# Last batch of a routed layer: its expert rows summed on TensorE by one-hot weights instead of by store and row fetch

**Trace summary.** The page is one execution under the profiler, slowest core; times in us unless marked ns, Lnnn a source line. Parts: engine busy times, 40 slices in busy tenths (PEclk is TensorE's granted clock), DMA queues, the critical chain, the costliest instruction groups (busy, mean ns, idle before and its releaser), DMA issues.

```text
span 657.6 us, 15540 instructions
## 1 busy us (share of the span) xinstructions
PE 572.5 (87%) x5117; PEld 430.4 (65%) x5166; DVE 408.9 (62%) x1135; ACT 401.5 (61%) x723; POOL 328.6 (50%) x441
## 2 busy tenths in 40 slices
...
GB/s 177 33 240 22 219 92 173 25 82 159 184 158 67 80 33 2 17 33 19 17 249 50 205 256 284 200 235 220 240 259 255 112 175 237 282 273 281 267 171 60
DMA packets 64734, 100.99 MB, mean 154 GB/s; under 512 B 9276, under 2 KB 50016, under 8 KB 64224
## 3 DMA queue, kind: packets, MB, share of 16 engines
...
q0 software_dynamic: 4096, 8.40, 4.0%
...
...
## 4 chain that ended last, share of the span: by engine, by line
PE 57%; DVE 20%; issue 10%; ACT 4%; DMA 4%; POOL 2%; SPq 2%; POOLq 0%; DVEq 0%; ACTq 0%
DVE negmax L1001 11%; PE banks L1386 10%; PE banks L1394 9%; PE banks L1307 9%; PE banks L1289 7%; PE banks L1228 5%; PE banks L1277 5%; PE banks L1369 4%; PE banks L1364 3%; PE banks L1279 3%; ACT probs L867 2%; DMA got<-ys,from_row 1%; PE banks L1247 1%; DMA wcur<-wtab 1%; ACT hblk L905 1%
## 5 line engine op out<-in xcount | busy, mean ns | idle before, releaser
L1001 DVE TENSOR_REDUCE negmax<-banks 128x2 f32<-128x768 f32 (+3 forms) x192 | 193.1, 1039 | 43.4 <-PE banks L1279 42.5
L867 ACT ACTIVATE probs<-banks 128x1024 f32<-128x1024 f32 (+2 forms) x192 | 157.0, 895 | 35.0 <-PE banks L1289 34.6
L743 POOL TENSOR_SCALAR_AFFINE_SELECT probs<-probs 128x512 f32<-128x512 f32 x128 | 79.5, 635 | 129.1 <-ACT probs L867 128.3
L905 ACT ACTIVATE hblk<-banks,wcur 128x128 f32<-128x128 f32 x340 | 95.3, 374 | 77.5 <-PE banks L1386 77.1
L1277 PE MATMUL banks<-kpad,qst 128*128 128x384 bf16 (+3 forms) x486 | 110.1, 299 | 12.3 <-issue 6.7
L767 POOL DMA_INDIRECT xs<-x2n,row x64 | 63.0, 984 | 95.4 <-DVE row L1085 70.5
L1386 PE MATMUL banks<-xblkT,wcur 128*128 128x128 f32 x680 | 94.9, 285 | 14.1 <-issue 9.2
L1386 PEld LDWEIGHTS banks<-xblkT,wcur 128*128 128x128 f32 x680 | 85.2, 196 | 22.0 <-issue 13.0
L1279 PE MATMUL banks<-future,identb 128*128 128x128 bf16 x512 | 96.1, 221 | 2.6 <-DVE negmax L1001 0.9
L1394 PE MATMUL banks<-wcur,hblk 128*128 128x128 f32 x680 | 91.9, 281 | 2.4 <-ACT hblk L905 1.9
L1289 PE MATMUL banks<-qmst,kpad 128*128 128x256 bf16 (+3 forms) x489 | 87.4, 298 | 7.1 <-DVE negmax L1001 2.7
...
## 6 DMA issues: line engine op xcount, KB each, us to landing
...
```

What stands on the lines that cost most here:

```text
L743: pool.affine_select(out=v, in_=v, compare_op=ALU.is_ge, fill=0.0, base=0, pattern=[[0, R], [1, P]], channel_multiplier=-1).then_inc(maske ...
L867: nc.scalar.activation(probs[:, g % 2, heads[0]:heads[-1] + 1, PCOL[tiles]:PCOL[tiles] + P * tiles], unit_view(PLACE["E", b, n], tiles), A ...
L905: ins = nc.scalar.activation(hblk[:, k % 3, q, :], one(PLACE["HB", g, s])[:, P * q:P * q + P], ACT.Gelu_apprx_tanh, bias=wcur[:, k % NW, 2 ...
L1001: dve.tensor_reduce(negmax[:, g, tiles - 1, heads[0]:heads[-1] + 1], unit_view(PLACE["M", b, n], tiles), AX.X, ALU.max, negate=True).then_ ...
```

**Timings so far.**

- time, median of 3 runs: 661.38 us (660.57 to 661.81)
- the profiled execution's own time: 659.27 us
- its span: 657.6 us
- PE busy: 572.5 us, 87%
- PEld busy: 430.4 us, 65%
- DVE busy: 408.9 us, 62%
- ACT busy: 401.5 us, 61%
- POOL busy: 328.6 us, 50%
- chain that ended last, by engine: PE 57%, DVE 20%, issue 10%, ACT 4%, DMA 4%, POOL 2%, SPq 2%

**Reference program.**

```python
x = x + attention(layernorm(x))        # x: 8 batches x 512 tokens x 128, 16 heads, causal
x = x + moe(layernorm(x))
def moe(x):                            # xf: 4096 tokens x 128, float32
    shared = gelu(xf @ Wfc_s + bfc_s) @ Wproj_s + bproj_s
    probs = softmax(xf @ Wr)                       # 8 experts
    topk_p, topk_i = top_k(probs, 2); topk_p /= sum(topk_p)
    for e in range(8):
        h = gelu(xf @ Wfc[e] + bfc[e]) @ Wproj[e] + bproj[e]
        routed += h * gate[:, e]                   # gate: topk_p at the two chosen experts, else 0
    return shared + routed
```

**Modification.** For batch 7, the only one of the last group, nothing is stored to and fetched from `ys`: 8 stores of pairs and 8 indirect DMAs (4 GA steps) go. In their place VectorE makes diagonal matrices of each token's compact row numbers and weights (DG), TensorE multiplies them by ones, which puts the numbers and weights of all 512 tokens on every partition (RB, four times four float32 products of 128x128), and ScalarE copies these out of PSUM (RE). For each of the 15 blocks VectorE compares the row numbers with those of the block, times the weights (SB, two instructions of 128x512), and TensorE multiplies the block's results by these matrices, 8 float32 products of 128x128, all adding into one PSUM bank (CM). At the end VectorE adds the bank to `acc` in two halves (CB). Groups 0 and 1 keep the old way. The order lists of all engines are new throughout: the steps are otherwise the same ones.

```diff
-        ys = [dram(f"ys{g}", (NBLK[g] * P, C)) for g in range(len(GROUPS))]
+        ys = [dram(f"ys{g}", (NBLK[g] * P, C)) for g in range(LAST)]
...
+        spare = probs[:, 0].rearrange("p r w -> p (r w)")
+        onesf = xn[:, 0, :]
+        token_rows = spare[:, 0:4 * T].rearrange("p (n t) -> p n t", n=4)
+        diagonals = spare[:, 4 * T:8 * T].rearrange("p (n i c) -> p n i c", n=4, i=NT)
+        sums = spare[:, 4 * T:4 * T + 2 * NSUM * T].rearrange("p (n k t) -> p n k t", n=NSUM, k=2)
...
+            def evacuate_rows(n):
+                act.wait_ge(spread_done, nth("RB", LASTB, n))
+                copy(token_rows[:, n, :], one(PLACE["RB", LASTB, n])).then_inc(token_rows_ready, 1)
...
+                if b == LASTB:
+                    dve.tensor_tensor(compact[:], row_f[:, b], from_f[:], ALU.subtract).then_inc(from_ready, 1)
+                    return
...
+            def spread_diagonals():
+
+                dve.wait_ge(from_ready, nth("SL", LASTB))
+                dve.wait_ge(pv_done, nth("PV", LASTB, 2))
+                dve.wait_ge(xn_turned, nth("T1", LASTB))
+                dve.memset(onesf, 1.0)
+                eye = ident[:].unsqueeze(1).to_broadcast([P, NT, P])
+                for k in range(2):
+                    dve.tensor_tensor(diagonals[:, k], eye, bc(compact[:, k], P), ALU.mult)
+                for k in range(2):
+                    ins = dve.tensor_tensor(diagonals[:, 2 + k], eye, bc(wtop[:, LASTB, :, k], P), ALU.mult)
+                ins.then_inc(diag_ready, 1)
+
+            def make_sums(s):
+
+                dve.wait_ge(token_rows_ready, after("RE", LASTB, range(4)))
+                if s >= NSUM:
+                    dve.wait_ge(summed, nth("CM", LAST, s - NSUM))
+                for k in range(2):
+                    ins = dve.scalar_tensor_tensor(sums[:, s % NSUM, k, :], token_rows[:, k, :], block_row[:, s:s + 1],
+                                                   token_rows[:, 2 + k, :], ALU.is_equal, ALU.mult)
+                ins.then_inc(sums_ready, 1)
+
+            def combine_summed(h):
+                dve.wait_ge(summed, nth("CM", LAST, NBLK[LAST] - 1))
+                dve.wait_ge(acc_ready, nth("SA", LASTB))
+                at = slice(NT // 2 * h, NT // 2 * h + NT // 2)
+                dve.tensor_tensor(acc[:, LASTB, at], one(PLACE["CM", LAST, 0]).rearrange("p (i c) -> p i c", i=NT)[:, at],
+                                  acc[:, LASTB, at], ALU.add).then_inc(out_ready, 1)
...
+                    if pg == LAST:
+                        dve.wait_ge(summed, after("CM", pg, range(2 * pp, 2 * pp + in_pair(pg, pp))))
+                    else:
+                        dve.wait_ge(y_stored[k % NY], 16 * (k // NY))
...
+            def spread_rows(n, place):
+
+                pe.wait_ge(diag_ready, 1)
+                for i in range(NT):
+                    ins = mm(one(place)[:, P * i:P * i + P], onesf, diagonals[:, n, i, :], start=True, stop=True)
+                ins.then_inc(spread_done, 1)
+
+            def add_up(g, s, place):
+                k = pairs_up_to(g, s // 2)
+                pe.wait_ge(sums_ready, nth("SB", g, s))
+                pe.wait_ge(yblk_ready, nth("YE", g, s // 2))
+                for i in range(NT):
+                    for k2 in range(2):
+                        ins = mm(one(place)[:, C * i:C * i + C], sums[:, s % NSUM, k2, P * i:P * i + P], yblk[:, k % NY, s % 2, :],
+                                 start=(s == 0 and i == 0 and k2 == 0), stop=(s == NBLK[g] - 1 and k2 == 1), skip_group_check=True)
+                ins.then_inc(summed, 1)
```

More of the change, by code:

```diff
@@ new lines @@
+    E.0.10@2 E.0.8@0 E.0.9@4 TP.0.0@6 TK.2.0@7 M.0.12@2 M.0.13@0 M.0.16@4 M.0.14@2 M.0.15@0 M.0.18@4
+    TK.2.1@6 M.0.19@2 PV.0.1@7 TM.0.2@6 M.0.22@0 M.0.20@4 E.0.17@6 E.0.12@2 TP.0.1@7 M.1.17@6 M.0.21@0
+    E.0.13@2 E.0.16@4 E.0.14@0 E.0.15@2 M.1.23@7 M.1.0@4 M.1.1@0 TM.0.3@6 M.1.4@2 PV.0.2@7 E.0.18@4 E.0.22@0
+    E.0.20@2 TP.0.2@6 E.0.21@4 TQ.2.0@7 E.0.23@6 M.1.2@0 E.0.19@2 M.1.3@4 M.1.6@0 M.1.7@2 M.1.10@4 PV.0.3@6
+    TM.1.0@7 M.1.9@0 M.1.8@2 TP.0.3@6 E.1.0@4 E.1.5@7 E.1.1@0 M.2.5@6 TO.0.0@5 E.1.4@2 TQ.2.1@4 E.1.3@0
@@ new lines @@
+    PJ.0.0@6 E.1.2@2 TM.1.1@5 M.1.12@0 M.2.11@6 E.1.8@2 E.1.11@7 QKV.3.0@5 PV.1.0@7 E.1.7@0 E.1.10@2 E.1.6@4
+    TP.1.0@6 T2.0.0@7 E.1.9@0 M.1.13@4 RL.0.0@6 H.0.3@7 H.0.1@6 H.0.0@5 PV.1.1@4 RK.0.0@6 H.0.2@7 M.1.16@0
+    M.1.14@2 Y.0.0@6 M.1.15@4 Y.0.1@6 TP.1.1@7 Y.0.2@6 M.1.18@0 Y.0.3@6 TM.1.2@7 M.1.19@2 M.1.22@4 M.1.20@0
+    E.1.17@6 QKV.3.1@7 E.1.12@2 M.1.21@0 M.2.17@6 E.1.13@4 E.1.16@2 E.1.14@0 M.2.23@6 E.1.15@4 M.2.0@2
+    TM.1.3@7 M.2.1@0 T1.4.0@5 M.2.4@2 E.1.18@4 PV.1.2@7 E.1.19@0 E.1.22@4 E.1.20@2 TP.1.2@6 E.1.21@0
@@ new lines @@
+    TK.3.0@7 E.1.23@6 M.2.2@2 M.2.3@0 TQ.3.0@6 M.2.12@2 M.2.13@4 M.2.16@0 TK.3.1@6 TM.2.0@7 M.2.14@2
+    M.2.15@0 E.2.5@6 PV.1.3@7 E.2.0@2 E.2.1@4 TP.1.3@6 E.2.4@0 E.2.2@2 M.3.5@6 TO.1.0@7 E.2.3@4 M.2.6@0
+    TM.2.2@6 PJ.1.0@7 M.2.7@2 M.2.10@4 PV.2.0@6 M.2.8@0 M.2.9@2 TP.2.0@6 M.2.18@4 E.2.12@0 E.2.17@6 TQ.3.1@7
+    M.2.19@4 M.2.22@0 T2.1.0@6 M.2.20@2 E.2.13@4 RL.1.0@6 H.1.1@7 H.1.3@6 H.1.2@5 TM.2.1@4 M.2.21@0 H.1.0@7
+    E.2.16@2 M.3.11@6 RK.1.0@7 Y.1.0@5 E.2.11@4 Y.1.1@5 E.2.6@0 Y.1.2@5 E.2.7@2 Y.1.3@5 E.2.10@0 E.2.8@2
@@ new lines @@
+    QKV.4.0@6 E.2.9@4 E.2.14@0 TM.2.3@7 E.2.15@2 M.3.1@4 QKV.4.1@7 M.3.0@0 M.3.4@2 T1.5.0@5 PV.2.1@4 M.3.2@0
+    PV.2.2@6 E.2.18@2 TP.2.1@7 E.2.21@4 TP.2.2@6 E.2.23@7 E.2.19@0 E.2.22@2 E.2.20@4 M.3.17@6 M.3.23@7
+    M.3.3@0 M.3.12@4 TK.4.0@6 M.3.13@2 M.3.16@0 TK.4.1@6 PV.2.3@7 M.3.15@4 M.3.14@0 TP.2.3@6 M.3.6@2 M.3.7@4
+    M.3.10@0 TM.3.0@7 TQ.4.0@6 TO.2.0@7 E.3.0@2 E.3.1@4 M.4.5@6 PJ.2.0@7 E.3.4@0 E.3.3@2 E.3.5@6 M.3.8@4
+    M.4.11@7 E.3.2@0 M.3.9@2 TM.3.2@6 M.3.19@0 TQ.4.1@5 QKV.5.1@4 QKV.5.0@6 TM.3.1@5 M.3.22@2 M.3.20@0
@@ new lines @@
+    T2.2.0@5 E.3.11@7 T1.6.0@5 E.3.6@2 RL.2.0@7 H.2.1@5 H.2.3@6 H.2.0@7 PV.3.0@4 H.2.2@6 RK.2.0@7 TP.3.0@5
+    E.3.7@0 Y.2.0@6 E.3.10@2 Y.2.1@6 E.3.8@4 Y.2.2@6 E.3.9@0 Y.2.3@6 M.3.21@2 M.3.18@4 E.3.13@0 E.3.17@6
+    TK.5.0@7 E.3.16@2 E.3.14@0 PV.3.1@5 TM.3.3@6 E.3.15@2 M.4.1@0 TP.3.1@6 E.3.18@4 E.3.19@2 E.3.23@7
+    M.4.0@0 E.3.22@4 M.4.17@6 E.3.20@2 M.4.4@0 E.3.21@4 M.4.23@6 E.3.12@2 TK.5.1@7 M.4.2@0 M.4.3@4 M.4.6@2
+    TQ.5.0@6 M.4.7@0 PV.3.2@7 TM.4.0@6 PV.3.3@5 TP.3.2@6 M.4.10@2 TP.3.3@7 M.4.8@0 M.4.9@4 E.4.5@6 E.4.0@2
@@ new lines @@
+    M.5.5@7 TO.3.0@6 M.4.12@0 E.4.1@2 PJ.3.0@6 M.4.13@4 M.4.16@2 M.4.14@0 TQ.5.1@6 QKV.6.1@7 E.4.4@4
+    M.5.11@6 M.4.15@2 E.4.2@4 M.4.18@0 E.4.3@2 QKV.6.0@5 TM.4.1@4 T2.3.0@4 M.4.19@2 M.4.22@0 RL.3.0@6
+    H.3.2@4 M.4.20@2 M.4.21@0 H.3.0@6 H.3.3@7 PV.4.0@4 H.3.1@6 TM.4.2@7 TP.4.0@4 E.4.6@0 RK.3.0@6 Y.3.0@7
+    E.4.7@2 Y.3.1@7 E.4.10@0 Y.3.2@7 E.4.8@2 Y.3.3@7 E.4.9@4 E.4.11@6 E.4.12@0 TM.4.3@7 E.4.13@2 M.5.0@4
+    E.4.17@6 T1.7.0@7 E.4.16@0 E.4.15@2 M.5.1@4 TK.6.0@6 E.4.14@0 M.5.4@2 M.5.2@4 M.5.3@0 PV.4.1@6 M.5.7@2
@@ new lines @@
+    E.4.18@4 TP.4.1@6 E.4.19@0 PV.4.2@7 E.4.22@2 E.4.20@4 E.4.21@0 TP.4.2@6 E.4.23@7 M.5.6@2 TM.5.0@6
+    M.5.10@4 M.5.8@0 TQ.6.0@7 E.5.0@2 PV.4.3@6 E.5.1@4 E.5.4@0 TP.4.3@6 E.5.2@2 E.5.3@4 M.5.17@7 TO.4.0@6
+    M.5.9@0 E.5.5@7 M.5.12@4 PJ.4.0@6 M.5.13@2 M.5.16@0 PV.5.0@6 TM.5.1@7 M.5.14@4 TQ.6.1@6 E.5.10@2
+    E.5.11@7 M.5.15@0 TP.5.0@6 E.5.6@4 E.5.7@2 E.5.8@0 T2.4.0@7 M.5.23@6 E.5.9@4 M.5.18@2 TM.5.2@6 RL.4.0@7
+    M.5.19@0 H.4.2@6 H.4.3@7 H.4.0@5 PV.5.1@4 RK.4.0@6 CT.0.0@7 H.4.1@5 TP.5.1@4 M.5.22@2 Y.4.0@6 M.5.20@0
@@ new lines @@
+    Y.4.1@6 E.5.17@5 Y.4.2@6 M.6.11@7 Y.4.3@6 M.5.21@0 E.5.12@2 E.5.13@4 M.6.5@6 E.5.16@0 E.5.14@2 TK.6.1@7
+    E.5.15@4 M.6.7@0 TM.5.3@6 M.6.6@2 QKV.7.0@5 E.5.23@6 QKV.7.1@7 E.5.18@2 PV.5.2@6 E.5.19@0 E.5.20@2
+    E.5.21@4 TP.5.2@6 E.5.22@0 M.6.10@4 M.6.8@2 TK.7.0@6 M.6.9@0 TK.7.1@7 M.6.19@4 PV.5.3@6 M.6.0@2 XT.0.0@7
+    TP.5.3@6 TM.6.1@5 M.6.1@0 M.6.2@2 XT.0.1@7 HB.0.0@4 TO.5.0@6 M.6.3@0 HB.0.1@7 M.6.4@2 M.6.14@0 HB.0.2@5
+    XT.0.2@7 YB.0.0@4 PJ.5.0@6 HB.0.3@7 YB.0.1@4 XT.0.3@6 HB.0.4@5 YB.0.2@6 E.6.7@2 HB.0.5@7 YB.0.3@6
@@ new lines @@
+    XT.0.4@5 E.6.10@0 T2.5.0@4 TM.6.0@6 E.6.6@2 M.6.17@5 M.6.23@6 TQ.7.0@7 YB.0.4@5 RL.5.0@6 YB.0.5@5
+    HB.0.6@6 H.5.0@5 HB.0.7@7 H.5.3@4 HB.0.8@6 E.6.4@2 YB.0.6@7 RK.5.0@5 HB.0.9@6 YB.0.7@7 XT.0.5@5 H.5.2@4
+    HB.0.10@7 XT.0.6@5 E.6.0@0 E.6.1@2 H.5.1@6 YB.0.8@5 TQ.7.1@7 YB.0.9@5 HB.0.11@6 Y.5.0@5 XT.0.7@4 Y.5.1@5
+    HB.0.12@4 Y.5.2@5 YB.0.10@6 E.6.2@0 YB.0.11@6 HB.0.13@7 E.6.3@2 XT.0.8@6 HB.0.14@4 Y.5.3@5 E.6.5@6
+    M.6.12@0 YB.0.12@7 E.6.8@4 YB.0.13@7 M.6.13@0 E.6.9@2 HB.0.15@7 E.6.11@6 HB.0.16@5 XT.0.9@4 M.6.16@0
@@ new lines @@
+    PV.6.0@4 YB.0.14@7 M.6.15@2 HB.0.17@6 YB.0.15@7 XT.0.10@5 HB.0.18@4 TM.6.2@7 TP.6.0@5 YB.0.16@6 PV.6.1@7
+    YB.0.17@6 HB.0.19@7 TP.6.1@6 XT.0.11@5 M.6.18@0 HB.0.20@6 YB.0.18@7 M.6.22@2 YB.0.19@7 HB.0.21@6
+    M.6.20@4 XT.0.12@7 M.6.21@0 E.6.13@2 HB.0.22@6 YB.0.20@5 E.6.12@0 YB.0.21@5 HB.0.23@7 TM.6.3@5 XT.0.13@4
+    E.6.16@2 HB.0.24@6 YB.0.22@7 E.6.23@5 HB.0.25@4 YB.0.23@7 M.7.6@2 XT.0.14@7 M.7.11@6 M.7.7@2 HB.0.26@7
```

(76 more changed lines are left out.)

256 lines of the change are left out of this document (79 added, 177 removed).

**Predicted.** TensorE was taken to bound the kernel from 560 us: 55 + 30 = 85 us of work and 3 us of waits end near 648 us, then a 4.5 us tail, span near 653 us against 657.6. Predicted 656 us, range 647 to 668.

**Outcome.** Change in run time: +1.3%.

The changed kernel takes 668.22 us (median of 7 runs, 667.2 to 671.38) against 660.46 us for the kernel before (8 runs, 658.91 to 661.81), a ratio of 1.0129 with a 95% interval of 1.0108 to 1.015: 7.8 us slower. The ratio comes from the same runs but is not the quotient of the two medians; differences between kernels can come out 1 to 2 us apart by the two, and where it matters both are given. The forecast was 656 us, within 647 to 668 us.

A forecast was written before the change was run, and what follows sets the result against it.

The forecast's parts named there:

- The step that the new orders are neutral ahead of 560 us: All engines' order lists before 560 us: rewriting them was taken to cost nothing, with an error of several microseconds.
- The tail: Stores, row fetches and combination after TensorE's last matmul: 21.6 us was to shrink to some 4.5 us, 17 us less.
- The price of the sums on TensorE: Last group on TensorE: 26.7 us for the sums and 3.6 us for spreading the rows, 30 us in all.
- The step that these 30 us fill the idle time: TensorE from 560 us: added work fills the 15 us idle between 560 and 636 us, leaving 3 us of waits.
- about 6 us of low clock won back: TensorE from 560 to 636 us: some 6 of 61 us busy is low-clock loss; dense work should keep full clock.
- The prediction's rival: Last group: idle time at first rows and weights can't be filled, clock stays low; about 669 us, chance of slower 0.27.

**Why the prediction was wrong.**

**The main cause of the loss is the new orders, and in them the table loads of ScalarE.** The changed kernel took 668.22 us, 7.8 us more than the kernel before, where 5 us less was forecast. The change rewrote every engine's list, and in the new lists ScalarE changes between exponential and gelu 18 more times: 62 table loads of 1.283 us instead of 44, 23 us more. From 320 to 470 us ScalarE is busy 127.8 us instead of 112.8 us, and from 380 to 470 us 23% of the chain of waits are table loads. In the kernel before, ScalarE's largest entry of table loads there has 1.4%. With both gelus replaced by the identity, so that no tables change, the changed kernel takes 661.65 us instead of 668.22 us, and the kernel before 659.58 us instead of 660.8 us. The loads cost the new orders 6 to 8 us, by the medians and by the ratios to the kernel before (1.0129 with, 1.0008 without), and the old ones nothing that can be measured. The replacement takes all loads away and not just the 18 added ones; that the loads cost the new orders this much is shown, how much each of them costs is not.

**The step that the new orders are neutral ahead of 560 us failed.** The prediction put them at nothing, with an error of several microseconds and no row for it, and that error was the outcome. The list of the last group's blocks came 11.1 us later, at 589.4 us, and TensorE idled 9.2 us more ahead of it. With the new orders and the old way of storing and fetching the kernel took 668.05 us, as slow as the whole change, though a part of that may lie in how the ends of its lists were joined. In the changed kernel 5.8 us of TensorE's work moved behind 560 us (it was busy 505.6 us up to there instead of 511.4 us): from 560 us on it had 96.8 us of work and 5.9 us of waits, where 85 and 3 us were forecast, and was done at 662.6 us instead of 648 us.

**The tail was forecast nearly right.** The time behind TensorE's last matmul was to go from 21.6 us to 4.5 us; it went from 22.0 us to 3.3 us.

**The price of the sums on TensorE was right.** Forecast were 30 us, at 0.89 us for eight instructions. The 240 instructions of the sum products and the 32 that spread the rows run at that pace: of the last 48, 5.52 us long, eight take 0.9 us. In the kernel with the sums and the old orders, from 560 us on, they stand as follows; each row counts in the ends that overlap the next row's starts (all rows of the stretch add up to 102 us, where TensorE was busy 90.3 us), so that their 33.8 us are more than what they added. PE as a whole is busy 27 us more there than in the kernel before.

```profile
L1477 PE MATMUL banks<-yblk,probs 128*128 128x128 f32 x240 | 29.5, 279 | 2.2 <-DVE yblk L1202 2.1
...
L1468 PE MATMUL banks<-probs,xn 128*128 128x128 f32 x32 | 4.3, 279 | 0.0
```

Two instructions are one float32 product of 128 columns, 222 ns (0.89 us for eight). The Trainium skill, page "FP8 and Floating Point Precision", section "TensorE Precision Notes", gives a true float32 product as four passes through the array; at 2.4 GHz four times 128 columns are an estimate of 213 ns, and the trace's 222 ns agree to 4%.

**The step that these 30 us fill the idle time failed.** The prediction counted 15 us of idle time from 560 us on, of which 12 would be filled, and about 6 us of low clock won back: work of 85 us, waits of 3 us, TensorE done at 648 us. With the sums and the old orders TensorE was busy 90.3 us from 560 us on and idle 8.8 us, and was done at 659.0 us. Of the idle time 6 us were filled and not 12. Of the 5 us of work too many, 2.2 us had moved behind 560 us from the stretch ahead of it; the rest is that the clock gave back some 3 us and not 6, an estimate from the busy times (61.1 + 30.3 + 2.2 - 90.3), with the granted clock at 0.89 again from 620 to 636 us. Over the whole span idle time fell by 3.6 us only. So 27 us of work stood against 18.7 us of tail and 3.6 us of idle time, and that kernel took 663.35 us, 2 to 3 us (0.32%, 0.08 to 0.57%) more than before. Even without the new orders the sums gave no gain, where 5 us were forecast.

**The prediction's rival came near the time by another way.** It said that the idle time sits at the arrival of the last group's first rows and weights and can't be filled, that the clock stays low, and put the time at 669 us. The 668.22 us fit, but by luck: by the run with the old orders only 2 to 3 us of the loss come from the sums. The largest gap, 6.3 us from 590 to 605 us, was filled to within 0.7 us, and the clock was 1.00 in every stretch from 560 us on in the changed kernel.

The two prices add up within their intervals: some 2 us for the sums, some 6 us for the loads, 7.8 us measured. What stays open is whether the new orders would be level with the old ones if they had as few changes of function: it was not tried to group the exponentials and gelus in them.

The Trainium skill, page "ScalarE: Activation LUTs", section "Table sets: the hidden batching unit", says to batch activations by set and not by function. This case bears that out for the new orders, whose loads cost 6 to 8 us, and not for the old ones, whose 43 loads cost nothing measurable. Its section "What ACT_TABLE_LOAD costs" gives 1283 ns for the load, which the trace shows too, and a drain on top, some 2.66 us for every change; by that the 18 changes would be an estimate of 48 us. The trace of the changed kernel shows no such drain: a load starts at 396.32 us, right behind the activation that ends at 396.30 us, and the next activation starts at 397.61 us. A change costs 1.3 us here. In the timeline of ScalarE in the changed kernel:

```profile
394.64 1.66 ACT L929 ACTIVATE hblk<-banks,wcur 128x128 f32<-128x128 f32 x6
396.32 1.28 ACT L891 ACT_TABLE_LOAD   x1
397.61 0.60 ACT L891 ACTIVATE probs<-banks 128x512 f32<-128x512 f32 x1
```
